# Second attention of a tower kernel: 64 rows a head by selection products, the next group's preparation in one block

### What is the reference?

```python
def _L0_ffn_ref(x, ...):            # x: (16, 496, 128), H = 8, HD = 16
    q = (x @ Wq + bq).reshape(b, s, H, HD)      # k and v likewise
    scores = jnp.einsum('bqhd,bkhd->bhqk', q, k) / jnp.sqrt(jnp.float32(HD))
    attn = jax.nn.softmax(scores, axis=-1)
    o = jnp.einsum('bhqk,bkhd->bqhd', attn, v).reshape(b, s, d) @ Wo + bo
    h = _layernorm(x + o, ln1_g, ln1_b)
    t = h.reshape(b * s, d)
    probs = jax.nn.softmax(t @ gate_W + gate_b, axis=-1)
    idx, gw = jnp.argmax(probs, axis=-1), jnp.max(probs, axis=-1)
    ...                             # expert idx of each token, times gw
```

### What was edited?

The projection of a group gives queries and keys of four heads together in 128 features. It is rounded to a high part by ScalarE, the high part is taken off again in PSUM by a product with minus the identity (`take_high`), and ScalarE keeps the rest as a low part. Products with selection matrices (`spread`, loaded with the weights) lay both parts out in 64 rows a head, two heads in one bank: all terms of the split product of a head, and the place of the maximum, then stand in one contraction of 128 rows. A score tile takes one product instead of two, and a unit of work is one token tile of two heads. The four maximum rows of a group (per tile and head) go back into the queries by eight transposes and one addition over 992 elements (`turn_max2`, `keep_max2`) instead of one small product and one copy a head. Each group has eight steps of one maximum unit (next group) and one score unit (this group); behind them stand `take_high`, `spread` for the group after next, `turn_max2` and `mix2`. The routing of a batch row is moved, and in the expert stage the output buffer `y` has four places instead of two (YB). The core of the diff, removed lines mostly left out:

```diff
+YB = 4
...
+P_WKQ, P_WV, P_WO, P_GW, P_B, P_SEL = 0, 256, 384, 512, 520, 522
+P_END = P_SEL + 8 * 128
...
+        def loop_units(values):
+            units = [(kind, i) for i in range(8) for kind in ("max", "score")]
+            if values:
+                units.insert(6, ("v", 0))
+            return units + [("q", 0), ("k", 0), ("turn", 0)]
...
+            def project2(m, g, b):
+                pe.wait_ge(z2_split, b + 1)
+                w = slice(P_WKQ + 128 * g, P_WKQ + 128 * (g + 1))
+                split_product(pm[:, 0:S], v_hi[:, w], v_lo[:, w], zc_hi[:, :], zc_lo[:, :]).then_inc(p2_made, 1)
+            def take_high(m):
+                pe.wait_ge(xh_done, m + 1)
+                pe.matmul(pm[:, 0:S], minus[:, :], x_hi2[:, :], start=False, stop=True, skip_group_check=True).then_inc(p2_less, 1)
+            def spread(b, g, kind, m, at, made):
+                pe.wait_ge(xl_done, m + 1)
+                pair_free(pe, b, g, kind)
+                for i in range(2):
+                    dst = bank2(g, kind)[:, i, 0:S]
+                    pe.matmul(dst, sel[:, at + 2 * i, :], x_hi2[:, :], start=True, stop=False)
+                    mm = pe.matmul(dst, sel[:, at + 2 * i + 1, :], x_lo2[:, :], start=False, stop=True)
+                mm.then_inc(made, 1)
+            def max_unit(b, g, i):
+                m, (t, n) = b * G2 + g + 1, unit(i)
+                if i == 0:
+                    pe.wait_ge(q2_done, m + 1)
+                    pe.wait_ge(k2_done, m + 1)
+                pair_free(pe, b, g, "max", i)
+                for a in range(2):
+                    mm = pe.matmul(bank2(g, "max", i)[0:R, a, 0:S], q2[1 - g][:, n, t * R:(t + 1) * R], k2[1 - g][a][:, n, :],
+                                   start=True, stop=True)
+                mm.then_inc(s2_made, 1)
+            def turn_max2(b, g):
+                m = b * G2 + g + 1
+                pe.wait_ge(max2_done, 8 * m + 8)
+                pair_free(pe, b, g, "turn")
+                for n in range(2):
+                    for t in range(NT):
+                        mm = pe.transpose(bank2(g, "turn")[:, n, t * R:(t + 1) * R], mx2[1 - g][:, t, n, :], ident[0:R, 0:R])
+                mm.then_inc(max2_turned, 1)
+            def score_unit(b, g, i):
+                m, (t, n) = b * G2 + g, unit(i)
+                if i == 0:
+                    pe.wait_ge(qf_done, m + 1)
+                pair_free(pe, b, g, "score", i)
+                for a in range(2):
+                    mm = pe.matmul(bank2(g, "score", i)[0:R, a, 0:S], k2[g][a][:, n, t * R:(t + 1) * R], q2f[g][:, n, :],
+                                   start=True, stop=True)
+                mm.then_inc(st2_made, 1)
+            def values2(b):
+                pe.wait_ge(zc_ready, b + 1)
+                pair_free(pe, b, 0, "v")
+                for t in range(NT):
+                    mm = pe.matmul(tiles(bank2(0, "v")[:, 0, :])[:, t, :], zc[:, t * R:(t + 1) * R], w2a[:, P_WV:P_WV + D],
+                                   start=True, stop=True)
                 mm.then_inc(v2_made, 1)
...
+            def row2(b, post, routes, last=False):
                 for g in range(G2):
+                    m = b * G2 + g
+                    more = not (last and g)
+                    for i in range(8):
+                        if more:
+                            max_unit(b, g, i)
+                        score_unit(b, g, i)
+                        if i == 0 and (g or post):
+                            turn_o4(m - 1)
+                        if g == 0:
+                            if i == 1 and routes:
+                                rank(b - 2)
+                            if i == 2:
+                                values2(b)
+                            if i == 3 and post:
+                                turn_o(b - 1)
+                            if i == 5 and post:
+                                out_product(b - 1)
+                        elif post:
+                            if i == 3:
+                                turn_t(b - 1)
+                            if i == 5:
+                                logits(b - 1)
+                        if i == 6 and not last:
+                            if g:
+                                if post:
+                                    pe.wait_ge(lg_done, b)
+                            elif post:
+                                pe.wait_ge(u_done, b)
+                            project2(m + 2, g, b + 1)
+                    if not last:
+                        take_high(m + 2)
+                        spread(b, g, "q", m + 2, 0, xq_made)
+                        spread(b, g, "k", m + 2, 4, xk_made)
+                    if more:
+                        turn_max2(b, g)
+                    mix2(b, g, post)
...
+            def high_part(m, g):
+                act.wait_ge(p2_made, m + 1)
+                act.activation(x_hi2[:, :], pm[:, 0:S], ACT.Identity, bias=w2a[:, P_B + g:P_B + g + 1]).then_inc(xh_done, 1)
+            def low_part(m, g):
+                act.wait_ge(p2_less, m + 1)
+                act.activation(x_lo2[:, :], pm[:, 0:S], ACT.Identity, bias=w2a[:, P_B + g:P_B + g + 1]).then_inc(xl_done, 1)
+            def keep_q2(m, g):
+                act.wait_ge(xq_made, m + 1)
+                act.copy(q2[g][:, :, :], bank2(g, "q")[:, :, 0:S]).then_inc(q2_done, 1)
+            def keep_k2(m, g):
+                act.wait_ge(xk_made, m + 1)
+                for a in range(2):
+                    r = slice(64 * a, 64 * a + 64)
+                    last = act.activation(k2[g][a][r, :, :], bank2(g, "k")[r, :, 0:S], ACT.Identity, bias=cst[r, C_NEG:C_NEG + 1])
+                last.then_inc(k2_done, 1)
+            def exps(m, g, i):
+                t, n = unit(i)
+                act.wait_ge(st2_made, 8 * m + i + 1)
+                if i == 0 and (not isinstance(m, int) or m):
+                    act.wait_ge(o4_made, m)
+                act.activation(prob2[:, 2 * n:2 * n + 2, t, :], bank2(g, "score", i)[0:R, :, 0:S], ACT.Exp,
+                               scale=float(E2) ** -0.5).then_inc(exp2_done, 1)
...
+            def row2(b, post, last=False):
                 for g in range(G2):
...
+                    m = b * G2 + g
+                    for i in range(8):
+                        exps(m, g, i)
+                        if i == 0 and (g or post):
+                            keep_o4(m - 1)
+                        if post and not g and i == 4:
+                            keep_of(b - 1)
+                        if post and g and i == 4:
+                            keep_t(b - 1)
+                    if not last:
+                        high_part(m + 2, g)
+                        low_part(m + 2, g)
+                        keep_q2(m + 2, g)
+                        keep_k2(m + 2, g)
+                    if g and post:
+                        exp_logits(b - 1)
...
+            def maxima2(m, g, i):
+                t, n = unit(i)
+                dve.wait_ge(s2_made, 8 * (m + 1) + i + 1)
+                dve.tensor_reduce(mx2[1 - g][:, t, n, 32 + t:32 + t + 65:64], bank2(g, "max", i)[0:R, :, 0:S], AX.X,
+                                  ALU.max).then_inc(max2_done, 1)
+            def keep_max2(m, g):
+                dve.wait_ge(max2_turned, m + 2)
+                dve.tensor_tensor(q2f[1 - g][:, :, :], q2[1 - g][:, :, :].bitcast(F32), bank2(g, "turn")[:, :, 0:S],
+                                  ALU.add).then_inc(qf_done, 1)
...
+                    more = not (last and g)
+                    for i in range(8):
+                        if more:
+                            maxima2(m, g, i)
+                        if i == 0:
+                            if g or post:
+                                norm_o(m - 1, 1 - g)
+                            if g and post:
+                                norm_u_end(b - 1)
+                        if g == 0:
+                            if i == 2 and routes:
+                                route(b - 2)
+                            if i == 3:
+                                keep_v2(b)
+                            if i == 4 and routes:
+                                label(b - 2)
+                            if i == 6 and post:
+                                add_bias(b - 1)
+                        if g and i == 6 and post:
+                            gate_start(b - 1)
+                    if post and g:
+                        gate_pick(b - 1)
+                    if more:
+                        keep_max2(m, g)
+                    if post:
+                        if g:
+                            gate_end(b - 1)
+                        else:
+                            norm_u(b - 1)
...
-                dve.tensor_tensor(y[k % 2][:, :, :], po[k % 2][:, 0:TC * D].rearrange("p (t n) -> p t n", t=TC),
+                dve.tensor_tensor(y[k % YB][:, :, :], po[k % 2][:, 0:TC * D].rearrange("p (t n) -> p t n", t=TC),
```

(209 more changed lines are left out.)

361 lines of the change are left out of this document (79 added, 282 removed).

### What did one profiled run look like?

The page is one execution under the profiler, slowest core; times in us unless marked ns, Lnnn a source line. Parts: engine busy times, 40 slices in busy tenths (PEclk is TensorE's granted clock), DMA queues, the critical chain, the costliest instruction groups (busy, mean ns, idle before and its releaser), DMA issues.

```text
span 2406.8 us, 42756 instructions
## 1 busy us (share of the span) xinstructions
PE 2234.9 (93%) x13937; PEld 1782.4 (74%) x13937; DVE 1605.6 (67%) x3849; ACT 1200.4 (50%) x1751; POOL 402.3 (17%) x602
## 2 busy tenths in 40 slices
PE   8689999999999999999999979999999999994897
PEld 3368988898888888898889856666656565652786
DVE  1466766777666766676677758777877787783333
ACT  2454544445444545454444536655666565652442
POOL 1000000000000000000000011323323332333344
PEclk9679999999999999999999989999999999996998
DMA  4000000000000000000000000000000000001774
GB/s 116 0 1 1 1 0 0 0 0 0 0 0 0 0 0 0 0 0 0 0 0 0 0 0 1 10 9 17 9 9 13 13 9 9 15 11 52 257 249 119
DMA packets 25718, 55.32 MB, mean 23 GB/s; under 512 B 10198, under 2 KB 10204, under 8 KB 25552
## 3 DMA queue, kind: packets, MB, share of 16 engines
q1 hardware_dynamic: 13392, 41.42, 5.6%
q0 software_dynamic: 11712, 12.37, 2.0%
q10 hardware_dynamic: 576, 1.06, 0.1%
HBM read 40.10 MB, written 15.68 MB: 23 GB/s over the span
## 4 chain that ended last, share of the span: by engine, by line
PE 67%; DVE 17%; issue 6%; DMA 4%; POOL 3%; ACT 1%; DVEq 1%; POOLq 0%; SPq 0%; ACTq 0%
PE ps L508 22%; DVE mx L1216 6%; PE ps L481 5%; PE ps L519 5%; PE ps L495 4%; PE ps L496 4%; PE ps L454 3%; PE ps L456 3%; PE ps L455 3%; PE ps L416 3%; DMA out<-y,xr 2%; PE ps L636 2%; PE ps L620 2%; PE ps L621 2%; PE ps L488 1%
## 5 line engine op out<-in xcount | busy, mean ns | idle before, releaser
L508 PE MATMUL ps<-val,prob 124*128 124x129 f32 x4864 | 606.0, 275 | 0.2 <-ACT prob L862 0.2
L508 PEld LDWEIGHTS ps<-val,prob 124*128 124x128 f32 x4864 | 591.9, 192 | 18.5 <-ACT prob L862 0.4
L862 ACT ACTIVATE prob<-ps 124x992 f32<-124x992 f32 x256 | 243.5, 998 | 250.5 <-PE ps L496 250.5
L1148 DVE TENSOR_REDUCE mx<-ps 124x2 f32<-124x992 f32 x256 | 292.8, 1186 | 99.4 <-PE ps L481 99.3
L1216 DVE TENSOR_REDUCE mx<-ps 124x2 f32<-124x992 f32 x258 | 294.1, 1180 | 3.7 <-PE ps L605 1.7
L1423 POOL MEMSET prob<- 124x64 f32 (+6 forms) x224 | 70.0, 313 | 1305.1 <-PE ps L488 1288.6
L921 ACT ACTIVATE prob<-ps 124x992 f32<-124x992 f32 x256 | 246.6, 993 | 77.8 <-PE ps L621 75.9
L620 PE MATMUL ps<-qb,kb 128*124 128x496 f32 x512 | 212.2, 414 | 25.2 <-DVE mx L1216 15.7
L1123 DVE TENSOR_SCALAR mixed<-ps,rden 128x16 f32<-128x16 f32 (+7 forms) x944 | 209.3, 331 | 6.6
L495 PE MATMUL ps<-xb,yb 68*124 68x496 f32 x512 | 209.7, 410 | 0.8 <-DVE xb L1129 0.8
L496 PE MATMUL ps<-xa,ya 128*124 128x496 f32 x512 | 199.2, 389 | 0.0
(11 more groups left out here) (184 smaller groups left out, 3617.3 us busy)
## 6 DMA issues: line engine op xcount, KB each, us to landing
we<-in_moe_w SPq DMA_DIRECT2D x39, 578.0 KB, 4.8
xr<-routed SPq DMA_DIRECT2D x39, 258.0 KB, 4.0
toks<-in_xt SPq DMA_DIRECT2D x4, 750.0 KB, 9.7
routed<-pad SPq DMA_DIRECT2D x5, 258.0 KB, 4.2
out<-y,xr POOLq DMA_INDIRECT x78, 3.7
routed<-pad ACTq DMA_DIRECT2D x4, 258.0 KB, 4.3
mixed<-in_att_w SPq DMA_DIRECT2D x1, 1024.0 KB, 19.7
routed<-pay,place_i POOLq DMA_INDIRECT x64, 4.2
```

What stands on the lines that cost most here:

```text
L508: mm = pe.matmul(bank[:, at:at + D + 1], prob[h % 2][:, t, col:col + 128], val[:, t, h, :], start=opens and t == 0, stop=closes and t == N ...
L862: act.activation(prob[h % 2][:, 2 * half:2 * half + 2, offset(h):offset(h) + S], sc[0:R, 2 * half:2 * half + 2, 0:S], ACT.Exp, scale=1.0 / ...
L1148: dve.tensor_reduce(mx1[:, 64 + 2 * half:66 + 2 * half], sc[0:R, 2 * half:2 * half + 2, 0:S], AX.X, ALU.max).then_inc(max_done, 1)
```

### How long did it take before?

| what | before |
|---|---|
| median of 3 runs | 2408.48 us |
| profiled execution, own time / its span | 2408.66 us / 2406.8 us |
| TensorE matmuls busy | 2234.9 us (93%) |
| VectorE busy | 1605.6 us (67%) |
| ScalarE busy | 1200.4 us (50%) |
| mean granted TensorE clock | 0.966 of full speed |
| 1640 to 1720 us (second attention): PE / DVE / ACT busy of 80 us | 75.54 / 61.48 / 47.72 us, clock 1.00 |
| 2200 to 2406 us (experts): PE / DVE / ACT busy of 206 us | 156.83 / 70.99 / 74.17 us, clock 0.88 |

### What was predicted before the run?

TensorE sets the pace at about 46.9 us a batch row; added serial time makes 2 x (8.3 + 9.4 + 2 + 4.5) = 48.4, likely 49: +32 to +35 us over 16 rows, buffers -8, giving 2433 us, range 2355 to 2490.

### Faster or slower?

Change in run time: +4.6%.

The kernel after takes 2518.59 us (median of 4 runs, 2517.86 to 2520.59) against 2408.42 us before: ratio 1.0458, 95% interval 1.044 to 1.0476. It is slower by 110 us.

The account below looks back on a forecast made before the run.

Parts of the forecast that it names:

- TensorE and VectorE both do less.: Second attention, per batch row: TensorE loses about 5 us with the merged value products, VectorE some 6 us net.
- A block of 8.3 us a group.: Behind a group's last score unit: serial exponential, high and low part, spread products, transposes and mix, about 8.3 us.
- Steps of 15.9 us a group: Steps of each second-attention group: maxima 9.4 us, early turn about 2, side work no longer hidden 3 to 6.
- the early turn of the mix result: Inside the steps: it waits behind an exponential and a copy, about 2 us in which both engines stand.
- Four buffers in the expert stage, about -8 us.: Expert stage: four buffers take away most of VectorE's store waits (up to 4.88 us) and TensorE's 1.65 us, about -8 us.

### Why was the prediction wrong?

The forecast was slower, 2433 us with a range of 2355 to 2490; the time is 2518.59 us. The direction held, and so did the two places of the loss that were named, the serial block and the steps. Their size did not, and three causes had no term: a wait for a shared PSUM bank, the clock, and the longer start of the second attention.

- **Main cause of the measured outcome.** The preparation of a coming group (taking off the high part, the low part, spreading the operands into 64 rows a head) stands in one serial chain behind the eight steps, where VectorE has no maxima and TensorE waits twice for ScalarE: 1.79 + 0.76 us in one group and 1.65 + 0.84 us in the other. With the same products and the same layout, but the projection, the two parts and the queries' spread laid between the steps, the kernel took 2369.55 us: 149 us less than after, and 39 us less than before. So the order costs more than the whole 110 us, and the layout itself is no loss: of the 39 us, 14 belong to the four output buffers, some 25 to the second attention. The move also took away the projection's wait for its PSUM bank (below), which was worth 17.9 us by itself and 48.0 us with the other pauses filled; the block and the clock behind it have the rest, some 100 us by this difference. With that wait removed and the pauses filled, but the preparation still behind the steps, the kernel took 2454.41 us, 84.9 us more than with the preparation between them.
- **"TensorE and VectorE both do less."** Right: over 15.5 rows VectorE went from 566 to 456 us busy, 7.1 us a row where 6 were forecast. TensorE's product time fell by only 59 us, 3.8 us a row where about 5 were forecast; with the preparation in the steps and the clock at 0.99, it fell by 102 us (690.2 to 587.7), 6.6 us a row.
- **"A block of 8.3 us a group."** Counted from the end of VectorE's last maximum to the next group's first maximum product, which follows the mix, it took 8.5 us in one group and 10.1 us in the other, whose products ran at half clock for about 3 us. The term for the clock was missing: eight products a group laid into the waits, more work and not less, took 16.2 us off the whole.
- **"Steps of 15.9 us a group" (9.4 for the maxima, 2 for the turn, 4.5 for side work).** This is the term that failed most: they took 19.4 and 16.8 us in the row looked at, together 4.4 us more than forecast. The forecast did not see that the projection in step 6 shares its PSUM bank with the output product and the logits, waits until VectorE has read them (1.51 and 0.93 us), and holds back the last maximum product behind it. With the output product and the logits in another bank the kernel took 2500.7 us, only 17.9 us less, because the clock fell; but with both this and eight extra products in the waits it took 2454.4 us, 48.0 us less than the 2502.4 us with the extra products alone, 3.1 us a row. The wait for the early turn of the mix result was rightly seen: the turn one step later saved 39.4 us, 2.5 of the 4 us a row that it was given.
- **The start, at nothing.** The forecast counted whole rows only. Before the first mix the kernel after loses 14.8 us more, because a whole group's maxima, instead of one head's, have to be made and turned ahead of the first score product, which comes 14.6 us later. With the preparation between the steps the first mix came 8.3 us earlier than in the kernel after; no run isolates this part.
- **Sum.** A row was forecast to rise by 2 us to 49 us. It rose from 47.2 to 54.4 us, 7.2 us, times 15.5 rows 111 us.
- **"Four buffers in the expert stage, about -8 us."** Right in kind, too small: -13.0 us in the trace, and the kernel before with this part alone gained 14.0 us.
- **What the range lacked.** Its upper end allowed for 80 us of loss, 5 us a row. Two missing terms, the bank and the clock, are together about 4 us a row (3.1 and 1.0), some 64 us in 15.5 rows, and the start is 14.8 us: with them the 2433 us would have been about 2512 us.

On the clock, the Trainium skill, page "TensorE: Matmul & The Clock Gate", section "What's actually happening", says that a gate lets the array run either at full or at half rate, by how busy it has lately been. The trace agrees: the stretches show 1.00 or about 0.50, and of 1686 windows of 0.5 us over the 15.5 rows only 28, no two of them adjacent, lie between 0.55 and 0.95. Starts 0.41 us apart at the lower level are what the same page's section "Wait — 56ns, not 53.3ns?" gives as an estimate for 496 columns (496 / 1.2 GHz = 413 ns); at full clock the trace has 0.22 to 0.23 us where the page's figures would give an estimate of 209 ns, and the measurement decides.

### What carries over to other kernels?

A chain that alternates between two engines (product, read, product, read) belongs between steps of independent work; behind them, each engine stands while the other has its turn, and so does a third that lives on the steps. Ahead of the first round of such a loop, count what has to be complete before the first product can start: larger units make that start longer. Before moving a product, list who else uses its PSUM bank and which reader frees it: a wait in an in-order queue also holds back the product behind it, on which another engine lives. When work is removed and engines come to stand, count the clock as a term too: short standing repeated in each round made the following products slower here.

### What was not expected of the hardware?

- TensorE's clock fell to its lower level although no single pause was longer than 1.79 us; between 1701.6 and 1705.9 us the engine was busy 1.75 of 4.3 us, and the clock was at 0.50 from 1705.9 to 1708.9 us. In the other group of the same row a like pair of pauses (1.65 and 0.84 us; busy 1.81 of 4.3 us from 1730.9 us) was followed by products at full clock; what decides between the two stayed open.
- Taking a wait away can lower the clock. With the output product and the logits in another bank than the projection, the mean clock from 1500 to 2100 us went from 0.96 to 0.91, which gave back 30 of the 48 us that the same edit was worth when the waits were filled with products; why the loss came more often there was not tried.
